# A graph layer with layer norm on one core: who loads the first pieces of adj, and how much of them is turned and split while h is made

## The chip, the cores and the metric

The kernel runs on one core of a Trainium2 chip. The metric is the device time of one launch in microseconds (us). Engines are named as the profile names them: PE is TensorE, PEld its weight loads, DVE is VectorE, ACT is ScalarE, POOL is GpSimd, SP is SyncE.

## The reference

```python
h = item_feat @ W_item.T + b_item          # item_feat: 10000 x 128
b = x @ W_user.T + b_user                  # x: 10000 x 128
y = x + relu(adj @ h + b)                  # adj: 10000 x 10000, float32
out = (y - mean(y)) / sqrt(var(y) + 1e-5)  # over the last axis
```

Nearly all of the traffic is adj, 400 MB in float32. The features (item_feat) are 5.12 MB.

## The kernel before

**Blocks, pieces, parts.** The rows of adj are worked in 19 blocks of 512 rows and a tail of 272 (computed as 288). The columns form 78 tiles of 128, and 16 columns that are left over. A tile takes 32 columns from each of four places, one per quarter of the partitions, so that a DVE transpose of 32x32 squares is enough to bring the columns onto the partitions. The 78 tiles are cut into 12 pieces of 6 or 7 tiles (`KINDS`, `PIECES`); a piece is loaded by four DMAs, one per quarter, of 384 to 448 KB (`load_piece`, L274). There are four buffers for it (`raw0` to `raw3`), so piece k+4 can be loaded once DVE has turned the whole of piece k. SP issues quarters 0 and 1, ACT issues quarters 2 and 3. Each piece is two or three parts, 30 parts in all.

**What happens to a part.** DVE turns it (`turn_part`, L577): into `adjT`, a ring of slots in SBUF, or for the four "D" parts of a block into PSUM (`d_turn`). A "W" part is multiplied in float32 as it stands. A "P" or "D" part is split into a high and a low half: ACT rounds it (`high_parts`, L517, the activation at L532), and POOL ("P", L322) or DVE ("D", `low_part`, L593) subtracts. PE then makes three matmuls for each of its tiles: high by h_high, high by h_low, low by h_high (L388). Ten parts are whole and 20 are split, 16 of these with their low half by POOL. ACT issues its two DMAs of piece k+4 in the middle of this work, ahead of the rounding of the last part of piece k.

**h.** Before block 0, h is made in 30 groups, one for each part, of one or three tiles: PE turns the features (`turn_feat`, L340), ACT copies them out of PSUM (`copy_featT`, L448), PE multiplies by the weights (`make_h`, L348), DVE adds the bias (`bias_h`, L571), and for the 20 split groups ACT rounds (`split_h`, L453) and POOL subtracts (L314). The bias results wait for this in two buffers. SP issues the 48 feature DMAs first, 96 or 112 KB each, then its share of pieces 0 to 3; ACT issues its share after the copies of groups 12, 17, 21 and 25 (`FIRST_LOADS`). DVE turns the two parts of piece 0 after the biases of groups 26 and 28 (`EARLY`). POOL does all 20 subtractions of h and then all of block 0. The features lie in the slots of `adjT`, so most slots are free only when a section of features (26 tiles) is turned.

**Order.** Each engine runs its own list in program order. The two blocks at the start and the two at the end are written out, and 16 blocks run in a loop of two.

Of the kernel before, what the change touches and what calls it, by code (L numbers as in the profile page):

```python
# [4 lines left out]
FP32 = mybir.dt.float32  # L5
# [4 lines left out]
P = 128  # L10
# [24 lines left out]
EARLY = (26, 28)  # L35
FIRST_LOADS = (12, 17, 21, 25)
# [14 lines left out]
def gnn_layer(nc, x, adj, item_feat, w_item, b_item, w_user, b_user, out):  # L51
# [47 lines left out]

    ctx = ExitStack()  # L100
    with ctx:
# [16 lines left out]
        high = [sb(f"high{s}", [P, PART, G, Q], FP32R) for s in range(HIGHS)]  # L118
# [32 lines left out]
        FEAT_SLOT = 2  # L151
        TILE = G * Q
        slots_flat = adjT[:, :, :, :].rearrange("p b g i -> p (b g i)")
        FEAT_AT = [FEAT_SLOT * PART * TILE + s * WIDTH * P for s in range(SECTIONS + 1)]
# [5 lines left out]
        featT_left_ps = y_ps[:, 0:P]  # L160
        h_left_ps = y_ps[:, P:2 * P]
# [5 lines left out]
        h_stage = [t[:, 0:PART, :] for t in xy]  # L167
# [3 lines left out]
        feat_loaded = [sem(f"feat_loaded{s}") for s in range(NPC)]  # L171
# [19 lines left out]
        h_high_done = sem("h_high_done")  # L191
# [75 lines left out]
        def load_feat(eng, k, quarters):  # L267
            s, b0, nb = PIECES[k]
            for q in quarters:
                row = LEFT + s * COLS + STRIDE * q + Q * b0  # L270
                eng.dma_start(feat[s][Q * q:Q * (q + 1), b0:b0 + nb, :],  # L271
                              item_feat[row:row + Q * nb, :].rearrange("(b j) f -> j b f", j=Q)).then_inc(feat_loaded[k], 16)
# [11 lines left out]
        def _(sp):  # L284
            for k in range(NPC):
                load_feat(sp, k, (0, 2, 1, 3))

            def load_block(row, rows, n, par):
                for k in range(NPC):
# [4 lines left out]
                    load_piece(sp, k, row, rows, (0, 1))  # L294
                    if k == X_LOAD:
                        if isinstance(n, int) and n < 2:
                            sp.wait_ge(h_low_done, NS)
# [6 lines left out]
        def _(pool):  # L304
# [5 lines left out]
            nc.gpsimd.memset(raw[0][0:Q, :, 0:Q - LEFT], 0.0).then_inc(ahead_zeroed, 1)  # L310
            for i in range(NS):

                pool.wait_ge(h_high_done, i + 1)
                nc.gpsimd.tensor_tensor(h_low[:, i, :, :], h_stage[i % 2], h_high[:, i, :, :].bitcast(FP32),  # L314
                                        ALU.subtract).then_inc(h_low_done, 1)

            def low_parts(row, rows, n, par):
                g = rows // Q
                for s in ON_POOL:
                    lo, hi = place(SPLIT[s])  # L320
# [111 lines left out]
        def _(act):  # L432
# [254 lines left out]
```

## Time and profile before

| | us |
|---|---|
| median of 3 runs | 1216.94 (1216.49 to 1218.39) |
| the profiled execution | 1216.14 |
| its span in the trace | 1214.2 |
| PE busy | 1189.9 (98%) |
| POOL busy | 1108.2 (91%) |
| DVE busy | 1080.0 (89%) |
| ACT busy | 672.8 (55%) |
| DMA, mean rate over the span | 343 GB/s |

The span runs from the first instruction to the last, and 1.9 us of the profiled execution lie outside of it. PE is busy for nearly the whole span; the profile's 40 slices show less only in the first, the second and the last one. In the trace a DMA share near 1.1 is the most that the table of stretches shows.

### The profile page before, as it was taken

The page shows a single profiled execution, that of the slowest core. Times are in us where ns is not written, and L with a number is a line of the kernel's source. Part 1 is how long each engine was busy: PE and PEld are TensorE (multiplying, and loading weights), DVE is VectorE, ACT ScalarE, POOL GpSimd, SP SyncE. Part 2 cuts the span into 40 slices and gives each one's busy share as a digit, 9 for nine tenths or more (in the row PEclk, how much of TensorE's full clock was granted, in tenths as well). Part 3 has the DMA queues.
Part 4 walks back from the last instruction along what each step waited for, and adds up shares of the span by engine and source line. Part 5 has one row for each costly group of instructions (what it writes and reads, how often), then busy time and mean ns, then how long its engine had stood idle before and what let it go on. Part 6 is the DMA issues. An engine that isn't in the chain of part 4 may idle for free.

```text
span 1214.2 us, 17415 instructions
## 1 busy us (share of the span) xinstructions
PE 1189.9 (98%) x4779; PEld 857.7 (71%) x4779; DVE 1080.0 (89%) x994; ACT 672.8 (55%) x635; POOL 1108.2 (91%) x348
## 2 busy tenths in 40 slices
PE   8899999999999999999999999999999999999996
PEld 7566767676767676767777776767676777776786
DVE  3889989898989898989899898989898989898974
ACT  5554655555555555555555656565555556565643
POOL 4789999999999999999999989898989999999995
PEclk9999999999999999999999999999999999999999
DMA  8999999999999999999999999999999999999983
GB/s 210 346 360 354 361 354 364 351 361 358 356 358 354 356 362 356 354 353 368 350 357 352 366 352 358 348 370 342 369 345 361 350 363 352 359 354 355 351 233 102
DMA packets 513206, 416.61 MB, mean 343 GB/s; under 512 B 16992, under 2 KB 508176, under 8 KB 513180
## 3 DMA queue, kind: packets, MB, share of 16 engines
q1 hardware_dynamic: 261636, 210.92, 54.3%
q10 hardware_dynamic: 251544, 205.37, 51.7%
q8 instruction: 13, 0.21, 0.1%
q14 instruction: 13, 0.11, 0.0%
HBM read 411.10 MB, written 5.12 MB: 343 GB/s over the span
## 4 chain that ended last, share of the span: by engine, by line
PE 52%; POOL 26%; issue 13%; DVE 3%; SPq 2%; ACT 1%; ACTq 1%; DMA 1%; POOLq 0%; DVEq 0%
PE acc L388 50%; POOL lows L322 26%; DVE adjT L587 2%; SPq L271 2%; ACTq L279 1%; DMA raw<-in_adj_dram 1%; ACT high L532 1%; PE acc L424 1%; PE y_ps L380 0%; PE xT_ps L371 0%; SPq L279 0%; PE acc L425 0%; DVE lows L593 0%; ACT xy L497 0%; DVE stats L617 0%
## 5 line engine op out<-in xcount | busy, mean ns | idle before, releaser
L322 POOL TENSOR_TENSOR lows<-adjT,high 128x1536 fp32r<-128x1536 f32 (+1 forms) x320 | 1086.9, 3435 | 72.8 <-ACT high L532 72.7
L587 DVE STREAM_TRANSPOSE adjT<-raw 128x1536 f32<-128x1536 f32 (+3 forms) x520 | 737.8, 1465 | 1.0 <-DMA raw<-in_adj_dram 0.3
L532 ACT ACTIVATE high<-adjT 128x1536 fp32r<-128x1536 f32 (+1 forms) x320 | 462.9, 1459 | 469.4 <-issue 187.6
L388 PE MATMUL acc<-high,h_high 128*128 128x512 f32 (+1 forms) x1200 | 544.3, 455 | 1.6 <-ACT high L532 1.6
L388 PE MATMUL acc<-high,h_low 128*128 128x512 f32 (+1 forms) x1200 | 463.5, 387 | 0.0
L388 PE MATMUL acc<-lows,h_high 128*128 128x512 f32 (+1 forms) x1200 | 336.9, 389 | 6.2 <-POOL lows L322 5.8
L388 PE MATMUL acc<-adjT,h_full 128*128 128x512 f32 (+1 forms) x720 | 335.6, 584 | 0.0
L388 PEld LDWEIGHTS acc<-high,h_high 128*128 128x128 f32 x1200 | 226.0, 188 | 88.1 <-issue 43.7
L388 PEld LDWEIGHTS acc<-high,h_low 128*128 128x128 f32 x1200 | 226.2, 189 | 84.5 <-issue 45.5
L388 PEld LDWEIGHTS acc<-lows,h_high 128*128 128x128 f32 x1200 | 221.3, 188 | 61.6 <-POOL lows L322 16.5
L388 PEld LDWEIGHTS acc<-adjT,h_full 128*128 128x128 f32 x720 | 134.3, 190 | 91.1 <-issue 76.3
L593 DVE TENSOR_TENSOR lows<-d_ps,high 128x1536 fp32r<-128x1536 f32 (+1 forms) x80 | 136.4, 1704 | 36.4 <-ACT high L532 36.3
L587 DVE STREAM_TRANSPOSE d_ps<-raw 128x1536 f32<-128x1536 f32 (+1 forms) x80 | 139.9, 1749 | 4.4 <-DMA raw<-in_adj_dram 2.9
L532 ACT ACTIVATE high<-d_ps 128x1536 fp32r<-128x1536 f32 (+1 forms) x80 | 113.4, 1417 | 12.1 <-DVE d_ps L587 11.5
L607 DVE TENSOR_TENSOR left_split<-xT_ps,left_split 32x512 fp32r<-32x512 f32 (+1 forms) x20 | 13.5, 675 | 52.0 <-ACT left_split L514 52.0
L314 POOL TENSOR_TENSOR h_low<-xy,h_high 128x384 fp32r<-128x384 f32 x20 | 19.9, 999 | 21.0 <-ACT h_high L453 21.0
L477 ACT ACTIVATE actT<-acc,b_user_col 128x512 f32<-128x512 f32 (+1 forms) x20 | 13.6, 678 | 33.8 <-PE acc L388 33.8
L497 ACT ACTIVATE xy<-y_ps,nbias,rstd 128x128 f32<-128x128 f32 (+1 forms) x80 | 29.7, 451 | 0.4 <-DVE nbias L633 0.4
L614 DVE TENSOR_TENSOR y_ps<-y_ps,xy 128x512 f32<-128x512 f32 (+1 forms) x20 | 14.0, 699 | 9.9 <-PE y_ps L380 9.4
L571 DVE TENSOR_TENSOR xy<-d_ps,b_item_all 128x384 f32<-128x384 f32 x20 | 11.1, 553 | 11.1 <-PE d_ps L348 9.3
L424 PE MATMUL acc<-xT,wT 128*128 128x512 f32 (+1 forms) x40 | 20.0, 582 | 0.0
L617 DVE BATCH_NORM_STATS2 stats<-y_ps 128x6 f32<-128x128 f32 (+1 forms) x80 | 17.8, 284 | 0.7
(51 smaller groups left out, 245.1 us busy)
## 6 DMA issues: line engine op xcount, KB each, us to landing
raw<-in_adj_dram ACTq DMA_DIRECT2D x228, 448.0 KB, 9.1
raw<-in_adj_dram SPq DMA_DIRECT2D x228, 448.0 KB, 8.8
raw<-in_adj_dram ACTq DMA_DIRECT2D x228, 384.0 KB, 9.3
raw<-in_adj_dram SPq DMA_DIRECT2D x209, 384.0 KB, 9.3
raw<-in_adj_dram SPq DMA_DIRECT2D x19, 416.0 KB, 8.3
xy<-in_x_dram SPq DMA_DIRECT2D x19, 256.0 KB, 8.0
out_dram<-xy ACTq DMA_DIRECT2D x19, 256.0 KB, 8.5
raw<-in_adj_dram SPq DMA_DIRECT2D x12, 252.0 KB, 5.0
```

The lines of the kernel that those rows point to most:

```text
L271: eng.dma_start(feat[s][Q * q:Q * (q + 1), b0:b0 + nb, :], item_feat[row:row + Q * nb, :].rearrange("(b j) f -> j b f", j=Q)).then_inc(fea ...
L314: nc.gpsimd.tensor_tensor(h_low[:, i, :, :], h_stage[i % 2], h_high[:, i, :, :].bitcast(FP32), ALU.subtract).then_inc(h_low_done, 1)
L322: nc.gpsimd.tensor_tensor(lows[:, lo:hi, 0:g, :], adjT[:, lo:hi, 0:g, :], high[s % HIGHS][:, :, 0:g, :].bitcast(FP32), ALU.subtract).then_ ...
L388: return nc.tensor.matmul(total, weights, moving[:, 0:g, :].rearrange("p g i -> p (g i)"), start=first, stop=final)
L424: nc.tensor.matmul(total, wT[:, 1, :], xT[:, 0:rows], start=False, stop=False).then_inc(xT_used, 1)
L477: nc.scalar.activation(actT[:, :].rearrange("f (t p) -> f t p", t=X)[:, :, 0:rows // X], acc[par][:, 0:rows].rearrange("f (p t) -> f t p", ...
L497: last = nc.scalar.activation(xy[par][0:m, t, :], y_ps[0:m, t * P:(t + 1) * P], ACT.Identity, bias=nbias[0:m, t:t + 1], scale=rstd[0:m, t: ...
L532: nc.scalar.activation(high[s % HIGHS][:, :, 0:g, :], source, ACT.Copy).then_inc(high_done, 1)
L587: nc.vector.transpose(dst, raw[k % RAWS][:, 0:g, at + lo * Q:at + hi * Q].rearrange("p g (b i) -> p b g i", i=Q)).then_inc(turned, 1)
L593: nc.vector.tensor_tensor(lows[:, place(SPLIT[s])[0]:place(SPLIT[s])[1], 0:g, :], d_turn[:, :, 0:g, :], high[s % HIGHS][:, :, 0:g, :].bitc ...
L614: nc.vector.tensor_tensor(y_t[0:m, :, :], y_t[0:m, :, :], xy[par][0:m, :, :], ALU.add).then_inc(y_added, 1)
L617: last = nc.vector.bn_stats(stats[0:m, t, :], y_ps[0:m, t * P:(t + 1) * P])
```

## The change

- **Loads.** ACT issues all four quarters of pieces 0 and 1 and quarters 2 and 3 of pieces 2 and 3, one at a time: one after the weights are copied, the rest after the copies of groups 0, 3, 6, 9, 12, 15, 18, 20, 22, 24 and 27. SP issues the features, and behind them quarters 0 and 1 of pieces 2 and 3. The features come in 28 DMAs; from the third load on each has 208 KB (13 tiles).
- **Turned early.** DVE turns parts 0 to 4 after the biases of groups 14, 16, 25, 26 and 27, and the 16 left columns after group 15.
- **Split early.** ACT rounds the first three split parts of adj (parts 1, 2 and 4) after the copies of groups 19, 28 and 29. POOL makes the low half of part 1 after the 13th subtraction of h.
- **h.** DVE rounds the first nine split groups instead of ACT. The bias results have four buffers, which lie in `high4`. ACT therefore waits for all of POOL's subtractions of h before it rounds into `high4`. The matmuls of h go to `acc`, and the turned features to `y_ps` and `small_ps`, so that `d_ps` is free. The first matmul of block 0 waits for the biases of 29 groups, where it waited for two.
- **Start.** PE makes ten transposes of the identity before it waits for the weights and six behind theirs; their results are not used. A one-column activation brings the table load ahead of the wait for the weights.
- SP's load of x in blocks 0 and 1 no longer waits for POOL.

```diff
-EARLY = (26, 28)
-FIRST_LOADS = (12, 17, 21, 25)
+EARLY = (14, 16, 25, 26, 27)
+EARLY_LEFT = 15
+EARLY_HIGHS = (19, 28, 29)
+EARLY_LOW = 12
+FIRST_LOADS = {0: ((0, 2),), 3: ((0, 1),), 6: ((0, 3),), 9: ((1, 0),), 12: ((1, 2),), 15: ((1, 1),), 18: ((1, 3),),
+               20: ((2, 2),), 22: ((2, 3),), 24: ((3, 2),), 27: ((3, 3),)}
+FEAT_LOADS = ((0, 0, 1), (0, 1, 2), (0, 2, 4), (1, 0, 2), (1, 2, 4), (2, 0, 2), (2, 2, 4))
+ROUND_BY_DVE = 9
+STAGES = 4
+WARM = (10, 6)
...
-        featT_ps = [d_ps[:, 2 * ROWS:3 * ROWS], small_ps[:, :]]
-        h_ps = [d_ps[:, s * ROWS:(s + 1) * ROWS] for s in range(2)]
+        featT_ps = [y_ps[:, :], small_ps[:, :]]
+        h_ps = [t[:, :] for t in acc]
...
             for i in range(NS):
-
-                pool.wait_ge(h_high_done, i + 1)
-                nc.gpsimd.tensor_tensor(h_low[:, i, :, :], h_stage[i % 2], h_high[:, i, :, :].bitcast(FP32),
+                wait_h_high(pool, i + 1)
+                nc.gpsimd.tensor_tensor(h_low[:, i, :, :], h_stage[i % STAGES], h_high[:, i, :, :].bitcast(FP32),
                                         ALU.subtract).then_inc(h_low_done, 1)
+                if i == EARLY_LOW:
+                    low_part(ON_POOL[0], ROWS, 0)
...
+            warm(WARM[0])
             pe.wait_ge(w_loaded, 32)
             for w in range(2):
                 last = nc.tensor.transpose(wT_ps[:, w * P:(w + 1) * P], w_nat[:, w, :], ident[:, :])
             last.then_inc(wT_done, 1)
+            warm(WARM[1])
...
-                        pe.wait_ge(h_biased, ENDS[k])
+
+                        pe.wait_ge(h_biased, max(ENDS[k], NP - 1))
                         ready = sum(q < ENDS[k] for q in SPLIT)
-                        pe.wait_ge(h_high_done, ready)
+                        wait_h_high(pe, ready)
                         pe.wait_ge(h_low_done, ready)
...
-                if g >= 2 and g - 2 in SPLIT:
+                if g >= 2 and g - 2 in SPLIT[ROUND_BY_DVE:]:
                     split_h(SPLIT.index(g - 2))
...
-                for k, at in enumerate(FIRST_LOADS):
-                    if g == at:
-                        load_piece(act, k, 0, ROWS, (2, 3))
+                for k, q in FIRST_LOADS.get(g, ()):
+                    load_piece(act, k, 0, ROWS, (q,))
+                if g in EARLY_HIGHS:
+                    act.wait_ge(turned, SPLIT[EARLY_HIGHS.index(g)] + 1)
+                    high_part(EARLY_HIGHS.index(g), ROWS, 0)
...
+                if g in SPLIT[:ROUND_BY_DVE]:
+                    dve.wait_ge(h_biased, g + 1)
+                    nc.vector.tensor_copy(h_high[:, i, :, :], dst).then_inc(h_high_by_dve, 1)
```

On DVE, the last groups of h and the first work on adj stand so before (`xy` and `h_full` rows are biases, STREAM_TRANSPOSE turns a part of adj):

```order
L571 TENSOR_TENSOR xy<-d_ps,b_item_all 128x384 [waits h_low_done,h_done] x2
L571 TENSOR_TENSOR h_full<-d_ps,b_item_all 128x128 [waits h_done]
L587 STREAM_TRANSPOSE adjT<-raw 128x1536 [waits raw_loaded0]
L602 STREAM_TRANSPOSE xT_ps<-raw 32x512 [waits ahead_zeroed]
L571 TENSOR_TENSOR xy<-d_ps,b_item_all 128x384 [waits h_low_done,h_done]
L571 TENSOR_TENSOR h_full<-d_ps,b_item_all 128x384 [waits h_done]
L587 STREAM_TRANSPOSE adjT<-raw 128x1536 [waits raw_loaded0]
L571 TENSOR_TENSOR xy<-d_ps,b_item_all 128x384 [waits h_low_done,h_done]
L587 STREAM_TRANSPOSE d_ps<-raw 128x1536 [waits h_biased,raw_loaded1]
```

In the change the same stretch of DVE (groups 25 to 29) is this, with `stages` for `xy`:

```order
L643 STREAM_TRANSPOSE d_ps<-raw 128x1536 [waits raw_loaded1]
L626 TENSOR_TENSOR h_full<-acc,b_item_all 128x128 [waits h_done]
L643 STREAM_TRANSPOSE adjT<-raw 128x512 [waits raw_loaded1]
L626 TENSOR_TENSOR stages<-acc,b_item_all 128x384 [waits h_low_done,h_done]
L643 STREAM_TRANSPOSE adjT<-raw 128x1536 [waits featT_done,raw_loaded1]
L626 TENSOR_TENSOR h_full<-acc,b_item_all 128x384 [waits h_done]
L626 TENSOR_TENSOR stages<-acc,b_item_all 128x384 [waits h_low_done,h_done]
L649 TENSOR_TENSOR lows<-d_ps,high 128x1536 [waits high_done,featT_done]
```

The three parts of piece 1 now stand between the last biases, and piece 0 has moved ahead of this stretch.

POOL's list from the first subtraction of h to the loop, before and in the change:

```order
L314 TENSOR_TENSOR h_low<-xy,h_high 128x384 [waits h_high_done] x20
L322 TENSOR_TENSOR lows<-adjT,high 128x1536 [waits high_done] x32
```

```order
L347 TENSOR_TENSOR h_low<-stages,h_high 128x384 [waits h_high_by_dve] x9
L347 TENSOR_TENSOR h_low<-stages,h_high 128x384 [waits h_high_by_act,h_high_by_dve] x4
L342 TENSOR_TENSOR lows<-adjT,high 128x1536 [waits high_done]
L347 TENSOR_TENSOR h_low<-stages,h_high 128x384 [waits h_high_by_act,h_high_by_dve] x7
L342 TENSOR_TENSOR lows<-adjT,high 128x1536 [waits high_done] x31
```

One low half of adj has moved ahead of the last seven subtractions of h, and 31 of the 32 of blocks 0 and 1 are left behind them.

## Rows read from the trace of the kernel before

**Rows 1.** Stretches: busy us of PE, PEld, DVE, ACT, POOL; clock, DMA share, GB/s.

```profile
0.00:10.00 10.00, 4.45 (x19) 3.74 (x20) 0.72 (x3) 2.65 (x4) 1.41 (x8) 1.00 0.78 191
10.00:20.00 10.00, 9.94 (x84) 9.47 (x84) 5.05 (x12) 7.36 (x19) 5.01 (x6) 1.00 0.86 222
20.00:30.00 10.00, 9.67 (x80) 8.69 (x79) 5.28 (x12) 7.43 (x17) 6.92 (x7) 1.00 1.03 217
30.00:40.00 10.00, 8.17 (x65) 7.25 (x64) 7.06 (x12) 6.05 (x14) 6.41 (x7) 1.00 1.10 359
...
240.00:600.00 360.00, 359.85 (x1386) 255.76 (x1385) 331.86 (x301) 201.26 (x178) 339.44 (x99) 1.00 1.09 357
```

**Rows 2.** Line L380: the turning back in blocks 1 and 9, durations, first and last start.

```profile
L380 PE MATMUL y_ps<-ident,actT x4: 271/272/273, 117.0 to 117.4; 128*128 128x128 f32 x4
L380 PE MATMUL y_ps<-ident,actT x4: 272/272/273, 589.0 to 589.4; 128*128 128x128 f32 x4
```

**Rows 3.** Timeline of PE in block 0: start, us, what, idle before and releaser.

```profile
39.79 2.74 PE L388 MATMUL acc<-adjT,h_full 128*128 128x512 f32 x6
44.11 0.50 PE L388 MATMUL acc<-high,h_high 128*128 128x512 f32 x1 [1.58 <-ACT high L532]
47.67 1.23 PE L388 MATMUL acc<-lows,h_high 128*128 128x512 f32 x3 [1.90 <-POOL lows L322]
...
73.79 0.96 PE L388 MATMUL acc<-lows,h_high 128*128 128x512 f32 x3 [1.33 <-POOL lows L322]
```

**Rows 4.** Timeline of POOL from the last subtraction of h to block 1.

```profile
42.12 1.00 POOL L314 TENSOR_TENSOR h_low<-xy,h_high 128x384 fp32r<-128x384 f32 x1 [1.58 <-ACT h_high L453]
...
48.43 20.78 POOL L322 TENSOR_TENSOR lows<-adjT,high 128x1536 fp32r<-128x1536 f32 x6 [0.82 <-ACT high L532]
70.25 3.48 POOL L322 TENSOR_TENSOR lows<-adjT,high 128x1536 fp32r<-128x1536 f32 x1 [1.04 <-ACT high L532]
...
79.87 34.64 POOL L322 TENSOR_TENSOR lows<-adjT,high 128x1536 fp32r<-128x1536 f32 x10 [2.00 <-ACT high L532]
```

**Rows 5.** Timeline of ACT: DMA issues after h, then those ahead of piece 5's rounding.

```profile
41.60 0.93 ACTq L279 DMA_DIRECT2D raw<-in_adj_dram  x2
...
65.05 3.60 ACTq L279 DMA_DIRECT2D raw<-in_adj_dram  x2
68.69 1.49 ACT L532 ACTIVATE high<-adjT 128x1536 fp32r<-128x1536 f32 x1 [3.63 <-issue]
```

**Rows 6.** Timeline of DVE: the end of h, then piece 5.

```profile
35.93 1.78 DVE L587 STREAM_TRANSPOSE adjT<-raw 128x1536 f32<-128x1536 f32 x1
...
38.37 0.53 DVE L571 TENSOR_TENSOR xy<-d_ps,b_item_all 128x384 f32<-128x384 f32 x1
...
60.98 1.79 DVE L587 STREAM_TRANSPOSE d_ps<-raw 128x1536 f32<-128x1536 f32 x1 [1.20 <-DMA raw<-in_adj_dram]
62.69 2.33 DVE L587 STREAM_TRANSPOSE adjT<-raw 128x512 f32<-128x512 f32 x2
```

**Rows 7.** DMA queues from 6 to 16 us: packets, MB, share (q1 is SP's).

```profile
q1 hardware_dynamic: 5091, 2.42, 102.2%
```

**Rows 8.** DMA queues from 20 to 26 us (q10 is ACT's).

```profile
q10 hardware_dynamic: 1045, 0.78, 59.4%
q1 hardware_dynamic: 851, 0.41, 30.9%
```

**Rows 9.** Timeline of PE: the weight matmuls of successive groups of h.

```profile
27.88 0.83 PE L348 MATMUL d_ps<-wT,actT 128*128 128x128 f32 x6
...
28.88 0.83 PE L348 MATMUL d_ps<-wT,xT 128*128 128x128 f32 x6
...
36.97 0.83 PE L348 MATMUL d_ps<-wT,xT 128*128 128x128 f32 x6
39.05 0.91 PE L348 MATMUL d_ps<-wT,actT 128*128 128x128 f32 x6 [1.25 <-DVE xy L571]
```

**Rows 10.** Table by stretch, columns as in rows 1: the stretch at half clock.

```profile
48.26:51.66 3.40, 3.40 (x8) 2.01 (x7) 2.92 (x4) 2.65 (x4) 3.23 (x1) 0.51 1.09 372
```

More of the change, by code:

```diff
@@ L98, in gnn_layer @@
     assert sum(nb for _, _, nb in PIECES) == SECTIONS * WIDTH and max(LOW_AFTER) < NP
+    BY_ACT = [[0]] + [[] for _ in range(RAWS - 1)]
+    for loads in FIRST_LOADS.values():
+        for k, q in loads:
+            BY_ACT[k].append(q)
     ctx = ExitStack()
@@ L117, in gnn_layer @@
         raw = [sb(f"raw{s}", [P, G, PIECE * Q]) for s in range(RAWS)]
-        high = [sb(f"high{s}", [P, PART, G, Q], FP32R) for s in range(HIGHS)]
+        base = -(-nc.sbuf_base // 32) * 32
+        high = [sb(f"high{HIGHS - 1}", [P, PART, G, Q], FP32R)]
+        high = [sb(f"high{s}", [P, PART, G, Q], FP32R) for s in range(HIGHS - 1)] + high
+        stages = nc.alloc_sbuf_tensor_at("stages", [P, STAGES, PART, P], FP32, offset=base)
+        assert STAGES * P <= G * Q
         h_high = sb("h_high", [P, NS, PART, P], FP32R)
@@ L166, in gnn_layer @@
         h_left_stage = staging[:, 4 * P:5 * P]
-        h_stage = [t[:, 0:PART, :] for t in xy]
+        h_stage = [stages[:, s, :, :] for s in range(STAGES)]
         w_loaded = sem("w_loaded")
         b_loaded = sem("b_loaded")
-        feat_loaded = [sem(f"feat_loaded{s}") for s in range(NPC)]
+        feat_loaded = [sem(f"feat_loaded{s}") for s in range(len(FEAT_LOADS))]
         feat_left_loaded = sem("feat_left_loaded")
@@ L284, in _ @@
         def _(sp):
-            for k in range(NPC):
-                load_feat(sp, k, (0, 2, 1, 3))
+            for j in range(len(FEAT_LOADS)):
+                load_feat(sp, j, (0, 2, 1, 3))
             def load_block(row, rows, n, par):
@@ L293, in load_block @@
                         sp.wait_ge(turned, nb * NP + ENDS[old])
-                    load_piece(sp, k, row, rows, (0, 1))
+                    load_piece(sp, k, row, rows, [q for q in range(NQ) if q not in BY_ACT[k]] if is_first(n) and k < RAWS else (0, 1))
                     if k == X_LOAD:
-                        if isinstance(n, int) and n < 2:
-                            sp.wait_ge(h_low_done, NS)
                         wait(sp, stored[par], (n - par) * 8)
@@ L329, in _, with warm @@
             pe.wait_ge(ident_step, 2)
+            def warm(count):
+                for i in range(count):
+                    nc.tensor.transpose(d_ps[:, (i % 2) * P:(i % 2 + 1) * P], ident[:, :], ident[:, :])
+            warm(WARM[0])
             pe.wait_ge(w_loaded, 32)
@@ L337, in turn_feat @@
                 wait(pe, featT_copied, g - 1)
-                pe.wait_ge(feat_loaded[PARTS[p][0]], 16 * NQ)
+                k = PARTS[p][0]
+                load = [j for j, (at, first, end) in enumerate(FEAT_LOADS) if at == s and first <= k % PER < end]
+                pe.wait_ge(feat_loaded[load[0]], 16 * NQ)
                 for r in range(m):
@@ L436, in _ @@
                          ).then_inc(b_loaded, 16)
+            act.wait_ge(eps_set, 1)
+            nc.scalar.activation(std[:, 0:1], eps[:, 0:1], ACT.Copy)
             act.dma_start(b_user_col[:, :], b_user.rearrange("(n a) -> n a", a=1)).then_inc(b_loaded, 16)
@@ L530, in high_parts @@
                             load_piece(act, k + RAWS - NPC, *nxt, (2, 3))
-                    wait_high(act, n, s)
-                    nc.scalar.activation(high[s % HIGHS][:, :, 0:g, :], source, ACT.Copy).then_inc(high_done, 1)
+                    if is_first(n) and s == HIGHS - 1:
+                        act.wait_ge(h_low_done, NS)
+                    if not (is_first(n) and s < len(EARLY_HIGHS)):
+                        high_part(s, rows, n)
                     if not last_of_piece:
@@ L636, in turns @@
                 for p in range(NP):
-                    if not (is_first(n) and p < ENDS[0]):
+                    if not (is_first(n) and p < len(EARLY)):
                         turn_part(p, rows, n)
```

61 lines of the change are left out of this document (36 added, 25 removed).

## The prediction

> **What bounds the kernel now.** I read the table by stretch first. From 240 to 600 us PE is busy for 359.85 of 360 us, and the DMA share is 1.09, as high as it is in any stretch [rows 1]. So in the steady part PE is the bound, and DMA keeps up with little to spare. The turning back of block 0 starts at 117.0 and that of block 8 at 589.0 [rows 2]: 472 us for eight blocks, 59.0 us each. The change touches nothing in that part. It can win only what block 0 and the making of h lose.
>
> How much is that? PE starts on block 0 at 39.79 [rows 3]. Block 1 reaches its turning back at 117.0, and that lies two pieces, 9.8 us of PE work, into the block (an estimate: two twelfths of 59.0), so block 0 ends near 107.2. It took 67.4 us where a block takes 59.0. PE's timeline names the losses: 1.58 us for a rounding by ACT, then 1.90 and 1.33 us for low halves by POOL [rows 3]. A further loss is the clock: from 48.26 to 51.66, after the first two of these waits, the granted clock was 0.51, the lower of the two levels, 1.2 GHz [rows 10], which costs about 1.7 us.
>
> These losses do not add up to what can be gained. The last wait that matters is what counts. PE waits at 73.79 for the eighth low half of POOL [rows 3]; the work that PE has left in the block then, about 33 us, brings it to its end with next to no further wait. POOL's timeline shows where that comes from: its last subtraction of h ends at 43.12, six low halves run from 48.43 in a row, the eighth starts at 70.25 after 1.04 us of waiting for ACT, and from 79.87 it runs ten in a row [rows 4]. The eighth waits for ACT's rounding at 68.69, which stood behind two DMA issues of 3.60 us in all [rows 5], and the part itself was turned at 65.02, in a run of DVE turns that began at 60.98 when piece 5 landed, DVE having waited 1.20 us for it [rows 6]. So the end of block 0 hangs on two chains: **the arrival of piece 5**, and **POOL's own queue behind h**. Whatever the change gains, it gains as much as the later of these two moves.
>
> **Chain 1, the pieces.** DMA moved 191, 222 and 217 GB/s in the first three stretches of 10 us, and 359 in the fourth, with shares of 0.78, 0.86 and 1.03 against 1.10 [rows 1]. From 10 to 30 us the unused share is (1.10 - 0.86 + 1.10 - 1.03) / 1.10 of 10 us, which is 2.8 us. In the first stretch (1.10 - 0.78) / 1.10 of 10 us is 2.9 us, but most of that passes before the first byte can land, and the first eight feature DMAs are as before; I count 0.4 us. The larger feature DMAs and ACT's loads from group 0 on keep both queues filled, so all of this can be recovered: 3.2 us. Piece 5 would land 3.2 us earlier. The bounds: nothing, if the mix of both queues runs worse than now; and 3.2 plus 2.7, if the 3.60 us of two DMA issues shrink to the 0.93 us that two took at 41.60 [rows 5]. I take 3.2.
>
> **Chain 2, POOL behind h.** With one low half made early, POOL has seven left up to the eighth, at 20.78 / 6 = 3.46 us each [rows 4]: 24.2 us. It can start on them when its last subtraction of h ends. Call that time X; the eighth low half is done at X + 24.2, against 73.7 before (70.25 + 3.48). The break-even is X = 49.5. So I need X, and that goes by the features.
>
> The last feature load holds the features of groups 25 to 29. Call its landing L. A group takes 1.00 us in the steady part of h (27.88 to 28.88 [rows 9]); the first bias of group 25 is possible about two groups later, L + 2.0. Then DVE is the bound: five biases of 0.53 (2.7 us), and between them the turns of parts 2, 3 and 4, 1.79 us for the first and 2.33 us for the other two [rows 6], 4.1 in all. Last bias at L + 8.8. ACT's rounding (about 0.5) and POOL's subtraction (1.00 [rows 4]) with their hand-overs make X = L + 10.5. That DVE's turns hold up h is seen in the kernel before: a turn at 35.93, with the left columns behind it, pushed the next bias to 38.37 [rows 6], and PE's next group went from 36.97 to 39.05, 2.1 us where 1.0 is usual [rows 9].
>
> L goes by bytes. By then 5.12 MB of features must land, and with them the adj quarters issued up to group 20: nine, of about 0.4 MB, 3.6 MB. Features alone went at 2.42 MB in 10 us, 242 GB/s [rows 7], adj alone at 359 [rows 1]. If the two simply add: 21.2 + 10.0 + 2.7 (start) = 33.9. For the mix the nearest rows are bad: from 20 to 26 us, 0.78 and 0.41 MB in 6 us, 198 GB/s, but with a share of 90.3% [rows 8] where 110% is full; kept full it would be 242 GB/s, and 8.7 MB then take 36.0 us, L = 38.7. At the 217 GB/s of the whole stretch from 20 to 30, with nothing gained by filling, L = 42.8. I take L = 35.5, in the lower half, since ACT issues one quarter for every three groups and the features have the DMA engines alone in between. X = 46.0, and the eighth low half is done at 70.2, 3.5 us earlier.
>
> **The other edits** I cost at nothing, each under a cover. The early matmuls on PE and the earlier table load can bring group 0 forward by up to about 2 us, but h is then held by features, not by PE; if they did not hold it, that would come on top. DVE's nine roundings of h (0.3 to 0.5 us each, an estimate from the bias of 0.53) go into the idle time that DVE has in 10 to 30 us, 5.05 and 5.28 of 10 busy [rows 1]. ACT's rounding of part 1 after group 19, about 1.49 us [rows 5], and its 11 further issues stand ahead of feature copies; ACT was busy for 7.4 of 10 us there [rows 1], so it has the room as long as the issues do not block. POOL's early low half (3.46 us) delays four subtractions of h, which have four buffers now. The new wait for 29 biases holds PE's first matmul of block 0 until about L + 8.3 = 43.8, 4 us later than 39.79. PE then does the work up to the eighth low half, about 25 us, and gets there at 69, before POOL: covered, by one microsecond. The half clock goes or comes in time that PE has to spare before 73.79.
>
> **Sum.** Chain 1 gives 3.2 us, chain 2 gives 3.5; the smaller counts. 1216.14 - 3.2 = 1212.9 for the profiled execution. The median of the runs before lies 0.8 above that execution, so on the median I predict 1213.7. About 0.2%, 2.4 us, is what a measurement of this kernel can tell from no change; the faster side begins at 1214.5, the slower at 1219.4.
>
> **Rival 1: the features starve, and it gets slower.** In 6 us of both queues, SP's queue moved 0.41 MB, 68 GB/s, where alone it had 242 [rows 7, 8]. ACT's loads now run beside the features from the first group to the last. If the mix moves 217 GB/s, L = 42.8, X = 53.3, the eighth low half at 77.5: 3.8 us slower, 1220.7. It decides from L = 39.0 on. For it speaks the row; against it, that ACT's issues wait for the groups, so that ACT cannot run ahead of the features. The Trainium skill ("DMA: Bandwidth & Descriptors", section "Issuing engines are not separate DMA queues") says that DMAs issued by different engines run on the same 16 DMA engines and interleave, so that a second issuer saves only issue time; section "Queues, rings and completion order" says that each DMA engine takes the queues in turn. The trace agrees: 851 packets of one and 1045 of the other in that stretch. By that rule this rival, at 1220.7, is what the change would do.
>
> **Rival 2: hidden anyway.** Features and pieces both come, but piece 5 lands when it did, since the bytes of the first 60 us are the same and the mix wastes what filling recovers; or L lies between 37.5 and 41. ACT's blocked issues stay. Then 1216.9, within 2 us. This also holds if PE, started 4 us later, becomes late itself.
>
> **Rival 3: much faster.** h runs at PE's pace: 30 groups of 1.0 or less from 6 us on plus the turns, PE starts block 0 near 40 as before and loses nothing in it. Block 0 ends at 40 + 59 = 99 instead of 107.2: 8.2 us, 1208.7. Against it: features at 1.0 us for three tiles are 197 GB/s and ACT's quarters another 140, together more than any stretch with features has shown.
>
> **Chances.** Forecast (a gain of 2.4 to 6.5 us) 0.45, rival 3 (more) 0.09, rival 2 0.28, rival 1 0.18. The range takes in the forecast, rival 2, half of rival 3 and about half of rival 1: 1208 to 1220. Faster 0.54, same 0.28, slower 0.18.
>
> **What would show it.** In the profile after: POOL's last subtraction of h ends near 46, and its eighth low half near 70; the wait of PE on POOL that stood at 73.79 moves to about 70; DVE's turn of part 15 starts near 57.8 instead of 60.98; the turning back of block 0 starts near 113.8 instead of 117.0 and the blocks stay at 59.0. The DMA share of 10 to 30 us is near 1.1. I am wrong if PE's wait for features appears in h for more than a few microseconds with L past 39, if ACT's issues block the feature copies, or if the gain of block 0 is lost again in block 1 because DMA, now behind a PE that is ahead, cannot follow.

## The result: slower, and the profile after

| | before | change |
|---|---|---|
| median | 1217.66 us (4 runs, 1216.49 to 1218.41) | 1226.32 us (4 runs, 1225.74 to 1228.77) |
| profiled execution, span | 1214.2 | 1224.4 |
| PE starts on block 0 | 39.79 | 50.71 |
| POOL's eighth low half ends | 73.73 | 82.98 |
| turning back of block 0 / block 8 starts | 117.0 / 589.0 | 126.7 / 598.0 |

The ratio is 1.0076, with a 95% interval of 1.0058 to 1.0093: 0.8% slower, where 1213.7 us and a range of 1208 to 1220 were predicted. Ratios here and below are of fast executions alone, against executions of the kernel before that were taken beside them (medians of 1217.47 to 1217.99 in the experiments); the median of 1217.85 in the table of the experiments counts one slow execution of 2457.88 us, and is 1217.43 without it. The steady part is untouched: 471.3 us for eight blocks, 58.9 each. The whole loss is there when block 0 is turned back, 9.7 us late. The turning back in blocks 1 and 9, which answers to [rows 2]:

```profile
L422 PE MATMUL y_ps<-ident,actT x4: 270/272/272, 126.7 to 127.0; 128*128 128x128 f32 x4
L422 PE MATMUL y_ps<-ident,actT x4: 271/272/273, 598.0 to 598.3; 128*128 128x128 f32 x4
```

The table by stretch of the change, with the columns of [rows 1]:

```profile
10.00:20.00 10.00, 7.77 (x62) 7.20 (x60) 6.05 (x13) 3.67 (x9) 4.12 (x5) 1.00 1.20 237
20.00:30.00 10.00, 6.99 (x61) 6.76 (x61) 6.80 (x14) 3.74 (x9) 4.96 (x5) 1.00 1.19 238
30.00:40.00 10.00, 7.01 (x59) 6.36 (x58) 6.93 (x11) 6.53 (x13) 5.21 (x5) 1.00 1.17 226
```

The last two columns are the surprise. From 10 to 40 us the DMA share is full, 1.20, 1.19 and 1.17, as the prediction wanted it, and yet only 237, 238 and 226 GB/s move; the third stretch had 359 before [rows 1]. PE, busy 9.94 and 9.67 of 10 us before, is busy 7.77 and 6.99. Its timeline says what it waits for:

```profile
14.88 0.52 PE L382 MATMUL small_ps<-ident,adjT 128*128 128x128 f32 x3 [2.20 <-DMA adjT<-in_L_gnn_item_feat_dram]
...
42.86 0.52 PE L382 MATMUL small_ps<-ident,adjT 128*128 128x128 f32 x3 [2.59 <-DMA adjT<-in_L_gnn_item_feat_dram]
...
50.71 2.84 PE L430 MATMUL acc<-adjT,h_full 128*128 128x512 f32 x6 [0.55 <-DVE h_full L626]
...
83.04 0.96 PE L430 MATMUL acc<-lows,h_high 128*128 128x512 f32 x3 [0.25 <-POOL lows L342]
```

Features starve: from the third of the seven feature loads on, PE waits at each new one for its landing (five waits, of 0.98 to 2.59 us), and the last one is there only at 42.8. This is L of the prediction. The last line is PE's wait for the eighth low half, which stood at 73.79 before; from there to the turning back PE waits for POOL twice more, for 0.39 and 0.24 us. The second part of the loss shows on POOL, as in [rows 4]:

```profile
38.77 3.45 POOL L342 TENSOR_TENSOR lows<-adjT,high 128x1536 fp32r<-128x1536 f32 x1
...
52.29 1.00 POOL L347 TENSOR_TENSOR h_low<-stages,h_high 128x384 fp32r<-128x384 f32 x1 [1.56 <-ACT h_high L499]
53.25 3.50 POOL L342 TENSOR_TENSOR lows<-adjT,high 128x1536 fp32r<-128x1536 f32 x1
59.09 3.50 POOL L342 TENSOR_TENSOR lows<-adjT,high 128x1536 fp32r<-128x1536 f32 x1 [2.34 <-ACT high L506]
64.14 3.47 POOL L342 TENSOR_TENSOR lows<-adjT,high 128x1536 fp32r<-128x1536 f32 x1 [1.55 <-ACT high L506]
69.14 13.84 POOL L342 TENSOR_TENSOR lows<-adjT,high 128x1536 fp32r<-128x1536 f32 x4 [1.53 <-ACT high L506]
```

The last subtraction of h ends at 53.29, so X = 53.3. One low half is done early, seven are left up to the eighth; they take 24.3 us of work and 2.34 + 1.55 + 1.53 = 5.42 us of waiting for ACT's roundings. The eighth ends at 69.14 + 13.84 = 82.98. Why ACT is late is in its timeline (lines with ACTq are its DMA issues) and in DVE's:

```profile
51.22 0.89 ACTq L307 DMA_DIRECT2D raw<-in_adj_dram  x2
...
52.20 4.13 ACTq L307 DMA_DIRECT2D raw<-in_adj_dram  x2
56.43 0.59 ACT L567 ACTIVATE left_split<-xT_ps 32x512 fp32r<-32x512 f32 x1 [4.28 <-issue]
...
62.57 1.49 ACT L506 ACTIVATE high<-adjT 128x1536 fp32r<-128x1536 f32 x1 [3.56 <-DVE adjT L643]
...
64.10 3.43 ACTq L307 DMA_DIRECT2D raw<-in_adj_dram  x2
67.58 1.49 ACT L506 ACTIVATE high<-adjT 128x1536 fp32r<-128x1536 f32 x1 [3.52 <-issue]
```

```profile
57.66 0.69 DVE L663 TENSOR_TENSOR left_split<-xT_ps,left_split 32x512 fp32r<-32x512 f32 x1 [3.20 <-ACT left_split L568]
...
64.66 3.44 DVE L643 STREAM_TRANSPOSE adjT<-raw 128x1536 f32<-128x1536 f32 x2 [0.59 <-DMA raw<-in_adj_dram]
68.71 1.79 DVE L643 STREAM_TRANSPOSE d_ps<-raw 128x1536 f32<-128x1536 f32 x1 [0.61 <-DMA raw<-in_adj_dram]
```

Two issues hold ACT for 4.13 us, and behind them stand ACT's and then DVE's split of the left columns. That makes POOL's first wait, and the second too: DVE, late by its wait of 3.20 us, turns the next part late, and ACT rounds it only at 62.57. Two more issues hold ACT for 3.43 us, which makes the third. Pieces 4 and 5 are there at 64.7 and 68.7; piece 5 was there at 60.98 before [rows 6]. But POOL makes its low halves of these two pieces, the sixth to the eighth, inside the row of four from 69.14 on, and waits for none of them: their late landing did not hold up the eighth low half. The DMA queues of the change from 52 to 56 and from 60 to 64 us, in that order:

```profile
q1 hardware_dynamic: 1047, 0.86, 111.7%
q10 hardware_dynamic: 29, 0.02, 1.9%
```

```profile
q10 hardware_dynamic: 959, 0.80, 107.7%
q1 hardware_dynamic: 54, 0.04, 5.9%
```

First nearly only SP's queue moves, then nearly only ACT's, at 219 and 210 GB/s with a share that is full; in the 4 us between them the one hands over to the other, at 224 GB/s. SP's loads write the quarters 0 and 1 of a buffer (partitions 0 to 63), ACT's the quarters 2 and 3. So for 4 us at a time one half of the partitions is written, then the other. That the two queues run one after the other, and that a full share then moves 210 GB/s, were the two things to explain. How SP came to be ahead is in its own timeline, here from 31 to 46 us:

```profile
31.15 14.88 SPq L307 DMA_DIRECT2D raw<-in_adj_dram  x6
```

These six are its halves of pieces 2, 3 and 4. Piece 0 was turned early, so its buffer was free, and SP issued its half of piece 4 by 46.0 and that of piece 5 at 50.24; ACT, whose issues stand in its list behind h, issued its half of piece 4 only at 51.22.

### The profile page after: what moved, and what is told of

It is laid out like the page before. It is cut to its first block, busy times and chain, and to the rows that moved or that the text cites. A ratio compares the mean times of both kernels' runs of the same rounds, so it can differ in the third digit from the quotient of the medians.

```text
span 1224.4 us, 17435 instructions
## 1 busy us (share of the span) xinstructions
PE 1194.6 (98%) x4795; PEld 859.7 (70%) x4795; DVE 1083.4 (88%) x1003; ACT 669.0 (55%) x627; POOL 1108.6 (91%) x348
## 4 chain that ended last, share of the span: by engine, by line
PE 85%; DVE 4%; POOL 3%; SPq 2%; DMA 2%; issue 1%; ACTq 1%; ACT 1%; DVEq 0%
PE acc L430 82%; POOL lows L342 3%; DVE adjT L643 3%; SPq L299 2%; PE acc L467 1%; DMA adjT<-in_L_gnn_item_feat_dram 1%; DMA raw<-in_adj_dram 1%; ACTq L307 1%; PE y_ps L422 1%; PE xT_ps L413 1%; DVE lows L649 1%; ACT high L506 1%; PE acc L468 0%; DVE d_ps L643 0%; DVE stats L673 0%
## 5 line engine op out<-in xcount | busy, mean ns | idle before, releaser
L663 DVE TENSOR_TENSOR left_split<-xT_ps,left_split 32x512 fp32r<-32x512 f32 (+1 forms) x20 | 13.5, 675 | 53.4 <-ACT left_split L568 53.4
L347 POOL TENSOR_TENSOR h_low<-stages,h_high 128x384 fp32r<-128x384 f32 x20 | 20.0, 1006 | 27.7 <-DVE h_high L630 17.2
L626 DVE TENSOR_TENSOR stages<-acc,b_item_all 128x384 f32<-128x384 f32 x20 | 11.0, 549 | 13.4 <-PE acc L390 13.3
## 6 DMA issues: line engine op xcount, KB each, us to landing
adjT<-in_L_gnn_item_feat_dram SPq DMA_DIRECT2D x20, 208.0 KB, 10.1
```

The lines of the kernel that those rows point to most:

```text
L347: nc.gpsimd.tensor_tensor(h_low[:, i, :, :], h_stage[i % STAGES], h_high[:, i, :, :].bitcast(FP32), ALU.subtract).then_inc(h_low_done, 1)
```

## The experiments

All times in us; the first three columns are from one profiled execution of each kernel, and the ratio is to the kernel before, with its interval.

| kernel | last subtraction of h starts | eighth low half ends | block 0 turned back | median | ratio |
|---|---|---|---|---|---|
| before | 42.12 | 73.73 | 117.0 | 1217.66 | |
| change | 52.29 | 82.98 | 126.7 | 1226.32 | 1.0076 [1.0058, 1.0093] |
| early loads alone | 48.98 | 79.35 | 122.4 | 1223.44 | 1.0058 [1.0041, 1.0075] |
| change, no early loads, no early work | 44.08 | 75.01 | 118.4 | 1217.85 | 0.9994 [0.9981, 1.0006] |
| change, no early work | 52.39 | 82.57 | 125.0 | 1225.58 | 1.0076 [1.0056, 1.0096] |
| loads later | 48.84 | 79.04 | 121.5 | 1221.08 | 1.0034 [1.0021, 1.0047] |
| loads later, early work | 50.96 | 79.35 | 121.8 | 1221.57 | 1.0033 [1.0020, 1.0046] |
| piece 4 together | 53.80 | 81.85 | 125.8 | 1225.10 | 1.0057 [1.0044, 1.0070] |
| one piece early | 47.74 | 78.09 | 122.0 | 1222.35 | 1.0033 [1.0020, 1.0046] |
| warm start | 43.74 | 74.87 | 118.1 | 1219.83 | 1.0014 [1.0003, 1.0025] |
| large feature DMAs | 43.22 | 74.11 | 117.5 | 1216.88 | 0.9992 [0.9983, 1.0000] |

In all eleven the turning back follows the eighth low half by 42.4 to 44.0 us. Together with PE's waits above, that says that POOL's queue behind h is what sets the end of block 0, as the prediction had it. One row shows how far single executions differ: up to its loads of piece 4 the kernel "piece 4 together" has the lists of the change, and still its last subtraction of h starts 1.5 us later. Differences of that size between two rows are not read as effects.

### What the DMA engines move, by half and by queue

A kernel of loads alone; each phase has its own lists for SP and ACT (kind, quarter, piece), and the next starts when all of it has landed:

```diff
+PHASES = [
+    ([("a", 0, 1), ("a", 1, 1), ...], []),
+    ([("a", 0, 1), ("a", 1, 1), ...], [("a", 2, 1), ("a", 3, 1), ...]),
+    ([("a", 0, 1), ("a", 1, 1), ...], [("a", 0, 4), ("a", 1, 4), ...]),
...
```

> Only DMAs, nothing is computed (the output is zeros): eight phases, each begun when the one before has landed. 0: SP alone loads quarters 0 and 1 of pieces of adj, 448 KB each. 1: SP quarters 0 and 1, ACT quarters 2 and 3. 2: both queues load quarters 0 and 1. 3: SP alone, all four quarters. 4: SP alone, features, 208 KB each. 5: features by both queues, SP quarters 0 and 1, ACT quarters 2 and 3. 6: SP features into quarters 0 and 1, ACT adj into quarters 2 and 3. 7: the same, but both into quarters 0 and 1. Theory A (a queue that works alone, one quarter of the partitions at a time, cannot fill the DMA engines): phases 0 and 3 near 210 GB/s, phase 1 near 370, phase 2 near 210, since in the change's trace the stretch from 54 to 66 us moved 203 to 234 GB/s with one queue active at a time. Theory B (those slow stretches are disturbances from outside): phases 0 and 3 near 350 like phase 1. For features: theory M (packets of 512 B limit the DMA engines themselves) gives 240 to 255 in phases 4 and 5 and 280 to 300 in phase 6; theory M2 (the mix of features and adj costs extra beyond that) gives 230 to 240 in phase 6, as in the change from 10 to 40 us; theory A gives clearly more in phase 5 than in phase 4.

One row lies in the middle of each phase, in order; the columns are busy us of DVE and POOL, then clock, DMA share and GB/s:

```profile
4.00:18.00 14.00, 0.00 (x0) 0.00 (x0) 1.00 1.13 213
26.00:30.00 4.00, 0.00 (x0) 0.00 (x0) 1.00 1.09 377
36.00:48.00 12.00, 0.00 (x0) 0.00 (x0) 1.00 1.13 208
56.00:66.00 10.00, 0.00 (x0) 0.00 (x0) 1.00 1.13 226
74.00:78.00 4.00, 0.00 (x0) 0.00 (x0) 1.00 1.18 226
84.00:88.00 4.00, 0.00 (x0) 0.00 (x0) 1.00 1.22 241
92.00:100.00 8.00, 0.00 (x0) 0.00 (x0) 1.00 1.15 290
106.00:120.00 14.00, 0.00 (x0) 0.00 (x0) 1.00 1.13 207
```

Quarters 0 and 1 by one queue move 213 GB/s, by both queues 208: a second queue into the same half adds nothing. With each queue in its own half it is 377. The share is full at 1.09 to 1.13 in all three. The fourth row is one queue whose DMAs go to the two halves in turn: 226. So it takes both, two halves written at the same time and, in these runs, two queues to do it; a second queue alone brings nothing, and a second half alone 6%. The Trainium skill's page "SBUF — State Buffer" (section "Door 1: The DMA port swizzle (why `[64,N]` ≈ `[32,N]`)") says that partitions 0 to 63 are reached through the same 8 of 16 ports as 0 to 31 are, and gives about 218 GB/s for 8 ports; the 213 here agrees with that rate, though no run shows the ports. The same page's section "Can I just issue two DMAs to hit both halves?" says no, at +6%. For the two halves by one queue the runs agree, 226 for 213. Two queues into two halves moved 377 where one moved 213, which is +77%, and there the measurement decides.

Features are another matter: by one queue 226, by both into different halves 241. With adj beside them it is 290 in different halves and 207 in the same one. So the part of theory A on features fell, and of theory M the 240 for one queue, while its 280 to 300 beside adj came. Features alone are held at 226 to 241 GB/s whatever the halves, and with adj in their own half the two together move 207, no more than adj alone in one half. What holds the features was not tested: they differ from adj in their rows (512 B against up to 896) and in the size of a DMA.

### The early loads alone, and without them

The first is the kernel before with the early loads and nothing else of the change; the second is the change with the loads of before and no early turning or splitting; the third is the change with its loads, and without that early work (its edit is the `EARLY` lines alone):

```diff
-FIRST_LOADS = (12, 17, 21, 25)
+FIRST_LOADS = {0: ((0, 2),), 3: ((0, 1),), 6: ((0, 3),), 9: ((1, 0),), 12: ((1, 2),), 15: ((1, 1),), 18: ((1, 3),),
+               20: ((2, 2),), 22: ((2, 3),), 24: ((3, 2),), 27: ((3, 3),)}
...
+            load_piece(act, 0, 0, ROWS, (0,))
...
```

> The kernel before with one part of the change: ACT loads all of pieces 0 and 1 and half of pieces 2 and 3, one quarter at a time from group 0 on; SP loads the rest behind the features. Theory starve (ACT's early loads delay the features and so h): slower than the kernel before by 7 to 10 us, PE waits for features in groups 5, 10, 15, 20 and 25, last subtraction of h after 50 us instead of 43.1. Rival (the larger feature DMAs or the early work on DVE and ACT do it): within 2 us of the kernel before.

```diff
-EARLY = (14, 16, 25, 26, 27)
-EARLY_LEFT = 15
-EARLY_HIGHS = (19, 28, 29)
-EARLY_LOW = 12
-FIRST_LOADS = {0: ((0, 2),), 3: ((0, 1),), 6: ((0, 3),), ...}
+EARLY = (26, 28)
+EARLY_LEFT = 26
+EARLY_HIGHS = ()
+EARLY_LOW = -1
+FIRST_LOADS = {12: ((0, 2), (0, 3)), 17: ((1, 2), (1, 3)), 21: ((2, 2), (2, 3)), 25: ((3, 2), (3, 3))}
...
-            load_piece(act, 0, 0, ROWS, (0,))
...
```

> The changed kernel with the loads of the kernel before (ACT quarters 2 and 3 of pieces 0 to 3 after groups 12, 17, 21 and 25, SP quarters 0 and 1 behind the features) and with the early work of the kernel before (parts 0 and 1 turned after groups 26 and 28, no early rounding, no early low half). Left of the change: 28 feature DMAs, rounding by DVE, four buffers, warm start, the wait for 29 biases. Theory starve: back at the kernel before or 1 to 4 us faster, h ends near 38. Rival: 3 us or more slower than the kernel before.

> The changed kernel with its own early loads, but the early work of the kernel before (parts 0 and 1 turned after groups 26 and 28, no early rounding, no early low half). Theory starve: the features still land near 42.7 us, so it stays slower than the kernel before by 8 to 13 us, 0 to 4 us slower than the change, since the early work that it leaves out has to be done after h. Rival (the early turns among the groups hold up h): it wins back 3 us or more against the change.

The loads alone cost 0.58%, 5.8 us, a little under the 7 to 10 that were expected. PE of that kernel waits for features seven times; the last of them:

```profile
43.44 0.52 PE L346 MATMUL d_ps<-ident,adjT 128*128 128x128 f32 x3 [0.92 <-DMA adjT<-in_L_gnn_item_feat_dram]
```

Without them the loss is gone (0.9994), though larger feature DMAs, four buffers for h, roundings by DVE, the early matmuls and the wait for 29 biases all stay: without early loads these cost nothing together. The last features land at 31.1 there, against 30.7 before. Nor do they gain: the last subtraction of h ends at 45.1, where 38 was expected.

Beside early loads the larger feature DMAs may not be free. With the small ones the last features are there at 43.4, and h ends 6.5 us later, at 50.0; in the change without early work they are there at 43.3, and h ends 10.1 us later, at 53.4. The last load of the small ones holds groups 28 and 29, that of the large ones 25 to 29, so that five groups wait for it and not two. These two kernels differ in other edits of h too, so this is argued and not shown.

The change without its early turning and splitting has the ratio of the change, so that work, a low half of 3.46 us included, brings nothing, where up to 4 us were expected. POOL's timeline of that kernel says why:

```profile
54.25 3.48 POOL L342 TENSOR_TENSOR lows<-adjT,high 128x1536 fp32r<-128x1536 f32 x1 [0.86 <-ACT high L506]
58.31 27.73 POOL L342 TENSOR_TENSOR lows<-adjT,high 128x1536 fp32r<-128x1536 f32 x8 [0.58 <-ACT high L506]
```

It has eight to make and waits 1.44 us; the eighth ends at 82.57, where the change, with seven to make and 5.42 us of waits, ends at 82.98. The 3.46 us won are lost again in 3.98 us of waits. And DMA moved 305 GB/s from 54 to 64 us there, with a share of 1.11, where the change moved 214 with a share of 1.13. Piece 0 is turned late there, so SP issues its half of piece 4 at 51.3 and ACT its own at 51.78: neither queue is ahead, and ACT's pairs of issues take 0.86 and 0.92 us where the change's second pair took 4.13.

### Why one queue runs ahead of the other

Again loads alone; ACT does some activations ("d") first, so that it issues while SP's queue is full:

```diff
...
-    ([("a", 0, 1), ("a", 1, 1), ...], [("a", 2, 1), ("a", 3, 1), ...]),
+    ([("a", 0, 1), ("a", 1, 1), ...], [("d", 12), ("a", 2, 1), ("a", 3, 1), ...]),
```

> Only DMAs and, on ACT, chains of 6 or 12 activations as a delay; output zeros. Phase 0: SP issues six quarters of adj (0 and 1), ACT four (2 and 3) at the same time. 1: ACT issues its four after 12 activations. 2: SP four, ACT four after 6 activations. 3: SP sixteen feature DMAs, ACT two of adj after 6 activations. 4: the features alone. Theory H (a DMA of one queue is held up behind what the other queue has issued): in phase 1 and 2 the first packet of ACT's queue comes 3 us or more after its issue, as in the change, where ACT issued at 51.22 and its queue moved nothing before 56. Rival: it comes within 1.2 us, as it does when the queues are empty, and the slow stretch of the change is for want of an issue. For the features: in phase 3 they take longer than in phase 4 by at least 3 us, which is more than the 0.9 MB of adj alone would need (2.4 us at 370 GB/s).

With both at once, 378 GB/s from 8 to 14 us; even there ACT, whose issue came 0.7 us behind SP's, has its first packet some 3 us after that issue. With ACT late, ACT issues at 24.75, and these are ACT's timeline and the DMA queues from 25 to 30 us, where only SP's appears:

```profile
24.75 3.28 ACTq L84 DMA_DIRECT2D raw<-in_adj_dram  x4
```

```profile
q1 hardware_dynamic: 1192, 1.04, 113.0%
```

The first packet of ACT's queue moves at 30.30, 5.6 us after the issue; for SP, with empty queues, it is 1.0 us. At that time 0.06 MB are left of the 2.75 that SP had issued. In the two phases after, ACT's first packet comes 5.2 and 4.1 us after its issue. The rates, columns busy us of DVE, ACT and POOL, clock, share, GB/s:

```profile
8.00:14.00 6.00, 0.00 (x0) 0.00 (x0) 0.00 (x0) 1.00 1.09 378
18.00:30.00 12.00, 0.00 (x0) 6.40 (x11) 0.00 (x0) 1.00 1.11 217
32.00:38.00 6.00, 0.00 (x0) 0.00 (x0) 0.00 (x0) 1.00 1.13 214
```

The same kind of loads, in the same halves, take the rate of one half for SP's part and then again for ACT's. What is issued late waits for what the other queue has issued already. The Trainium skill ("DMA: Bandwidth & Descriptors", section "Queues, rings and completion order"), which the prediction drew on, says that each DMA engine takes its queues in turn, packet by packet; counted from the issue, these 5 us without a packet of ACT's differ from that, and the measurement decides. Whether ACT's DMAs had reached the DMA engines by then, the trace does not show. With features it costs time directly: alone the last of sixteen DMAs landed 16.8 us after the first was issued, with 0.9 MB of adj issued meanwhile by ACT 20.9.

### Piece 4 of both halves together

The change, with SP holding its half of piece 4 until piece 1 is turned, so that both halves are issued close together:

```diff
-                        sp.wait_ge(turned, nb * NP + ENDS[old])
+                        sp.wait_ge(turned, ENDS[1] if is_first(n) and k == RAWS else nb * NP + ENDS[old])
```

> The change with one wait moved: in block 0 SP issues its two quarters of piece 4 when piece 1 is turned, about when ACT issues the other two, and no longer when piece 0 is. Theory H (in the change SP's quarters of pieces 4 and 5 go out before ACT's of piece 4, the DMAs are drained in the order of their issue, and so one half of the partitions is written at a time at 210 GB/s from 52 to 66 us): the stretch from 54 to 64 us moves 280 GB/s or more, piece 4 lands by 62 instead of 64.6, and the time falls by 1.5 to 4 us against the change. Rival (only the late h counts): within 1 us of the change, or slower for the idle time of SP's queue.

From 54 to 64 us this kernel and the change, in that order:

```profile
54.00:64.00 10.00, 10.00 (x42) 7.52 (x41) 9.44 (x8) 4.05 (x4) 9.55 (x4) 1.00 1.11 292
```

```profile
54.00:64.00 10.00, 9.32 (x39) 6.73 (x37) 6.77 (x6) 3.99 (x4) 6.25 (x2) 1.00 1.13 214
```

The rate comes back, piece 4 lands at 61.96 instead of 64.64, and POOL works for 9.55 of 10 us instead of 6.25. ACT's second pair of issues takes 1.48 us instead of 4.13, and POOL's waits between h and the eighth low half are 0.45 + 1.54 + 0.71 = 2.70 us instead of 5.42, less than the 2.88 of the kernel before. So in the trace the edit takes back the whole of this second part of the loss. That the eighth low half ends only 1.1 us earlier is because h ended 1.5 us later in this execution, before the edit can act. The medians differ by 1.2 us, where 1.5 to 4 were expected, and the two intervals overlap. The mechanism is shown; what it is worth in the time of the kernel these runs cannot tell from nothing.

### Later loads, and fewer early ones

Three kernels looked for a better place. The first two let ACT load after groups 16, 18, 21 and 24, without and with early work; the third is the change without early work and with piece 0 alone early:

```diff
-FIRST_LOADS = {12: ((0, 2), (0, 3)), 17: ((1, 2), (1, 3)), 21: ((2, 2), (2, 3)), 25: ((3, 2), (3, 3))}
+FIRST_LOADS = {16: ((0, 2), (0, 3)), 18: ((1, 2), (1, 3)), 21: ((2, 2), (2, 3)), 24: ((3, 2), (3, 3))}
```

> As e3_no_early_loads (the changed kernel without early loads and early work), but ACT issues its quarters 2 and 3 of pieces 0 to 3 after groups 16, 18, 21 and 24 instead of 12, 17, 21 and 25, so that the features have the DMA engines alone for longer and then both queues load adj into different halves of the partitions. Theory (what counts is that two queues write different quarters, and that features are not mixed with adj): piece 3 lands at 47 us or earlier (49.2 in e3), the last features at 31 or earlier, time 1 to 4 us below the kernel before. Rival (the DMA engines move the same bytes by then in any order): within 1 us of e3.

> The changed kernel with the loads of e5 and early work where the pieces can have landed: parts 0 to 3 turned after the biases of groups 23, 25, 28 and 29, part 1 rounded after the copy of group 27, its low half by POOL after the 18th subtraction of h. Theory (early work is worth what POOL is ahead by, once the loads do not starve h): 1 to 4 us faster than e5, 3 to 7 below the kernel before. Rival (the early turns hold up the last groups of h as much as they save): within 1 us of e5 or slower.

```diff
+FIRST_LOADS = {0: ((0, 2),), 3: ((0, 1),), 6: ((0, 3),), 17: ((1, 2), (1, 3)), 21: ((2, 2), (2, 3)), 25: ((3, 2), (3, 3))}
```

> As e4_no_early_work, but only piece 0 is loaded early by ACT (four quarters, after the weights and groups 0, 3 and 6); pieces 1 to 3 are loaded as in the kernel before. Theory starve (each early byte of adj takes the DMA engines from the features): in between, the last feature lands 3 to 6 us after that of e3_no_early_loads, and the time is 1220 to 1224. Rival (what hurts is ACT's later issues only): within 1 us of e3 (1217.9).

The expectation for later loads failed. The features did land earlier, at 28.7 instead of 31.1, and still it is 0.34% slower. ACT's timeline names a likely cause:

```profile
26.06 3.63 ACTq L306 DMA_DIRECT2D raw<-in_adj_dram  x1
...
32.62 2.33 ACTq L306 DMA_DIRECT2D raw<-in_adj_dram  x1
35.05 0.49 ACT L492 ACTIVATE xT<-y_ps 128x384 f32<-128x384 f32 x1 [2.52 <-issue]
```

Issues of 3.63 and 2.33 us stand ahead of the copies of features that PE waits for; a single issue takes 0.3 us where the queues have room. Without the shift there is one such issue in h, of 3.20 us. The last subtraction of h starts 4.8 us later than without the shift. Early work added to it, expected to gain 1 to 4 us, changed nothing (1.0034 and 1.0033).

With one piece early instead of all the ratio is 1.0033, and the last features land at 34.8, between 31.1 and 42.8: the loss follows the amount of adj that is put among the features, as was expected.

### Two starts that were left over

```diff
+            warm(10)
...
+            nc.scalar.activation(std[:, 0:1], eps[:, 0:1], ACT.Copy)
```

> The kernel before with the start of the change alone: ten and six transposes of the identity ahead of h on PE, the table load ahead of the wait for the weights. Theory: PE has the higher clock a few us sooner, h ends up to 1 us earlier, but block 0 hangs on the landing of the pieces, so within 1 us of the kernel before. Rival: 2 us faster.

```diff
+FEAT_LOADS = ((0, 0, 1), (0, 1, 2), (0, 2, 4), (1, 0, 2), (1, 2, 4), (2, 0, 2), (2, 2, 4))
...
-            for k in range(NPC):
-                load_feat(sp, k, (0, 2, 1, 3))
+            for j in range(len(FEAT_LOADS)):
+                load_feat(sp, j, (0, 2, 1, 3))
```

> The kernel before with the 28 feature DMAs of the change in place of 48. Theory: the features alone already keep the DMA engines 80 to 100% busy at 220 to 250 GB/s, so larger DMAs bring them no sooner; within 1.5 us of the kernel before. Rival (a deep queue ahead of ACT's DMAs holds these up): 2 us slower or more, with ACT's issues blocked for over 2 us in h.

The early matmuls and table load put on the kernel before gave 1.0014, an interval just above 1: a small loss, if anything, where no change or a gain of 2 us was expected. Features in fewer and larger DMAs, on the kernel before, land at 27.5 instead of 30.7, yet the last subtraction of h starts at 43.22 and the ratio is 0.9992, its interval reaching to 1: no gain that these runs can tell. None of the kernels clearly beats the one before.

## Why the prediction was wrong

**What held.** PE is the bound in the steady part, and the blocks stay at 58.9. The end of block 0 hangs on POOL's eighth low half; in eleven kernels it is turned back 42.4 to 44.0 us after it. The steps from L on: X = L + 10.5 was predicted, 53.3 - 42.8 = 10.5 measured; PE's first matmul of block 0 at L + 8.3 would be 51.1, and it was 50.71. ACT's issues did not block in h, 0.32 to 0.38 us each. The edits at nothing cost nothing where no early loads stand beside them (0.9994).

**The first step that failed** was "I take L = 35.5, in the lower half, since ACT issues one quarter for every three groups and the features have the DMA engines alone in between". L was 42.8, rival 1's value. The text had the 217 GB/s row for it and chose against it. The reason given was wrong: adj issued once is not over before the next feature load but is drained in its turn. For L = 35.5 the 8.7 MB would have had to move at 265 GB/s; this row of the change has what features and adj moved together:

```profile
2.70:42.80 40.10, 28.66 (x206) 25.89 (x204) 20.55 (x38) 17.18 (x38) 17.09 (x15) 1.00 1.12 233
```

That is 9.3 MB at 233 GB/s, where rival 1 had 8.7 MB at 217. Rate and bytes were both too low and cancel, so that its L came out right to the tenth is luck; that the mix would be slow is not.

**The second** was chain 1: "the unused share", 3.2 us to be recovered by keeping both queues filled. The share did rise, from 0.86 and 1.03 to 1.20 and 1.19. The bytes did not: 237 and 238 GB/s against 222 and 217, a gain of 0.36 MB in 20 us, and from 30 to 40 us 226 against 359, a loss of 1.33 MB. The share counts the time in which packets are under way, not what they could move; 1.13 goes with 208 GB/s and 1.09 with 377. What the prediction took for full, 1.10, was not even that: beside features the share went to 1.20. Piece 5 came at 68.71, not at 57.8.

**The third**, which made even rival 1 too small (1220.7 for 1226.3), was the term of 24.2 us from X to the eighth low half. It held seven low halves and no wait. It measured 29.7: 24.3 of work and 5.42 of waits, behind issues of 4.13 and 3.43 us, which blocked while the queues wrote one half after the other. Before, the waits on that way were 1.02 + 0.82 + 1.04 = 2.88 us, of which the prediction's own rows showed the last two. With it rival 1 adds up: the eighth low half at 53.3 + 29.7 = 83.0, 9.3 us later than before, and the block 9.7. The rival's mechanism was the right one, at 0.18; its price lacked that term.

In the prediction's signs: last subtraction 53.3 instead of 46, eighth low half 83.0 instead of 70, the turn at the landing of piece 5 (called part 15 there; counted from 0 it is part 12) at 68.71 instead of 57.8, turning back 126.7 instead of 113.8, blocks as said, share as said and of no use. The wait for features in h with L past 39, named as what would make it wrong, is what came.

In the trace the account closes. h ends 10.2 us later (53.29 for 43.12), one low half fewer behind it saves 3.5, and POOL's waits there grow by 2.5: 9.2 of the 9.3 us by which the eighth low half is late. How the 8.7 us of the medians split between late features and ACT's blocked issues stays open: the early loads alone cost 0.58% and the change 0.76%, and the two intervals overlap.

## What to carry to other kernels

Before a load is moved to where DMA seems to have room, look at GB/s beside the share: a share below full does not tell how many more bytes would move, and a full one at 210 to 240 GB/s means that one half of the partitions is written, or, in these runs, features. A load that is added to the half being written, or among the features, takes from whoever is waiting. Put beside each other loads that write different halves of the partitions, from two queues and issued at the same time; a load that is issued late queues behind all that the other queue has been given. And work made early on a chain is worth something only if its next inputs come early too.

## What the runs showed of the hardware

- Loads of adj into one half of the partitions move 213 GB/s from one queue and 208 from two; into both halves 377 from two queues, and 226 from one that takes the halves in turn. The DMA share is 1.13, 1.13, 1.09 and 1.13.
- Two queues are not served evenly from the start: the first packet of the late one came 4.1 to 5.6 us after its issue, when the other's earlier DMAs were all but done, against 1.0 us with empty queues.
- One adj load issued by ACT takes 0.3 us, and 2.3 to 3.6 us when the queues are full; everything that ACT does next stands behind it.
- Feature loads move 226 to 241 GB/s alone, and with adj beside them 207 (same half) to 290 (other half).
